# Self-attention heads of a unit on four row groups, the first unit by fp32 products with no packed operands

## The edit

The heads of a unit are now those whose features lie in four different 32-row groups of the projections (the head numbering is permuted in the tiles, the values and the result). The masked queries then keep 8 rows of each group, and one fp32 product of 32 rows serves one head, so that the products of different heads stand on different row groups. All 16 row tiles of the first unit and 12 of the second are made this way (`lead_tiles`), two to an instruction of VectorE. The transposed scores of the first unit (steps 0 to 3) are fp32 products too (`direct_scores`), and its packed operands are never loaded. In steps 0 to 4 the maxima are subtracted by 16 small bfloat16 products a step (`less_max`) where they used to be rows of Q9. The maxima are now split by GpSimd before they are transposed, the second half of x2 moves from VectorE to GpSimd, one part of each split from GpSimd to ScalarE, the row tiles of steps 0 to 5 become 0, 4, 5, 5, 5, 5 beside four pairs of lead tiles, and the stores and loads of the packed operands are fewer.

```diff
+LEAD_GROUPS = LEAD // 4
+DIRECT_STEPS = TB
+BY_ROWS = tuple(range(TB + 1))
...
-        mneg = sb("mneg", [MU, P])
-        mparts = R0[0:MU, 4096:4096 + UNITS * 3 * P // 2].bitcast(BF16).rearrange("p (u i c) -> p u i c", u=UNITS, i=3)
+        mrest = sb("mrest", [P, MU])
+        mparts = sb("mparts", [P, 3, MU], BF16)
+        mrows = R0[0:3 * MU, 4096:4096 + UNITS * P // 2].bitcast(BF16).rearrange("p (u q) -> p u q", u=UNITS)
+        row_of = sb("row_of", [3 * MU, MU], BF16)
...
+        q_d = nc.dram_tensor("q_d", (B, 3, HD, HG, 4, SEQ), BF16).ap()
+        k_d = nc.dram_tensor("k_d", (B, 3, HD, HG, 4, SEQ), BF16).ap()
...
+        K_0, Q_0, MASK_1, V_0, K_1, Q_1, V_1 = range(1, 8)
+        tiles_of = [0, 4, 5, 5, 5, 5] + [4] * (TB * UNITS - 5)
+        first_tile = [min(LEAD + sum(tiles_of[:st]), MU * UNITS) for st in range(TB * UNITS + 2)]
+        max_step = {2: 1}
+        for u in range(2, UNITS):
+            max_step[TB * (u - 1) + 1] = u
...
+            sp.wait_ge(parts_ready, 1)
+            store_parts(0, k_d, kparts)
+            sp.wait_ge(parts_ready, 2)
+            store_parts(0, q_d, qparts)
+            sp.wait_ge(x2_ready, TB)
+            sp.wait_ge(x2_pool, 2 * TB)
             load_packed(0, 1)
-            store_queries(0, 2)
-            store_queries(0, 3)
-            load_packed(0, 0)
             load_packed(0, 2)
-            load_max(0)
+            sp.wait_ge(parts_ready, 3)
+            store_parts(1, k_d, kparts)
+            sp.wait_ge(parts_ready, 4)
+            store_parts(1, q_d, qparts)
+            load_max(1)
             load_packed(0, 3)
-            sp.wait_ge(k_parts, 2)
-            for hg in range(HG):
-                store_keys(1, hg)
-            sp.wait_ge(q_parts, 2)
-            store_queries(1, 0)
-            store_queries(1, 1)
-            load_max(1)
-            store_queries(1, 2)
-            store_queries(1, 3)
             load_packed(1, 0)
...
+            pool.wait_ge(vc_ready, 1)
+            for t in range(TB, T):
+                pool.wait_ge(ld_slots[t // 2], 32)
+                for k in range(2):
+                    me.link(g.tensor_scalar(got0[:, t, k, :], got0[:, t, k, :], gate[0][:, k, t:t + 1], None, ALU.mult))
+                    ins = g.tensor_tensor(x2[:, t, :] if k else x1[:, t, :], got0[:, t, k, :], x1[:, t, :], ALU.add)
+                    ins.then_inc(x2_pool, 1)
+                    if k == 0:
+                        pool.wait_ge(x2_pool, 2 * (t - TB) + 1)
...
+            def split_maxima(u):
+                pool.wait_ge(s1_max, maxima_through(MU * (u + 1) - 1))
+                if u:
+                    pool.wait_ge(max_tp, u)
+                me.link(g.tensor_copy(mparts[:, 0, :], mcol[:, u, :]))
+                me.link(g.tensor_tensor(mrest[:, :], mcol[:, u, :], mparts[:, 0, :], ALU.subtract))
+                me.link(g.tensor_copy(mparts[:, 1, :], mrest[:, :]))
+                g.tensor_tensor(mparts[:, 2, :], mrest[:, :], mparts[:, 1, :], ALU.subtract).then_inc(max_parts, 1)
+            first_rest_of(kf, krest, kparts, 0, K_0)
+            first_rest_of(qf, qf[:, 0:SEQ], qparts, 0, Q_0)
+            third_part(krest, kparts, 0, 1).then_inc(parts_ready, 1)
+            third_part(qf[:, 0:SEQ], qparts, 0, 2).then_inc(parts_ready, 1)
+            value_bias(0, V_0)
+            first_rest_of(kf, kf[:, SEQ:N], kparts, 1, K_1)
+            first_rest_of(qf, qf[:, SEQ:N], qparts, 1, Q_1)
+            third_part(kf[:, SEQ:N], kparts, 1, 3).then_inc(parts_ready, 1)
+            split_maxima(0)
+            third_part(qf[:, SEQ:N], qparts, 1, 4).then_inc(parts_ready, 1)
+            value_bias(1, V_1)
+            for u in range(1, UNITS):
+                split_maxima(u)
...
-            def negate_max(u):
+            def negate_max(u, at):
                 act.wait_ge(max_tp, u + 1)
-                if u >= 1:
-                    act.wait_ge(max_parts, u)
...
             std_of(2, 2, [0])
             evac_xT(2, V_LN1, [0])
+            std_of(2, 2, [1])
             evac_projection(0, 0)
-            std_of(2, 2, [1])
-            evac_masked(0)
+            act.wait_ge(vc_ready, 4)
             evac_projection(0, 1)
-            for h in range(1, 4):
-                evac_masked(h)
-            negate_max(0)
+            cast_rest(krest, kparts, 0, 1)
             evac_xT(2, V_LN1, [1])
+            cast_rest(qf[:, 0:SEQ], qparts, 0, 2)
+            s.activation(qmask[1], bank(2), ACT.Identity, bias=hmask[:, 1, 1:2], scale=hmask[:, 0, 1:2]).then_inc(qk_ready, 1)
+            evac_values(0)
             evac_projection(1, 0)
             evac_projection(1, 1)
-            act.wait_ge(v_mm, 2)
-            s.copy(vaug[:, TB:T, :, 0:HD], bank(0).rearrange("p (t h d) -> p t h d", t=TB, h=NH)).then_inc(qk_ready, 1)
+            cast_rest(kf[:, SEQ:N], kparts, 1, 3)
+            evac_values(1)
+            s.activation(tmp8[0:1, 0:1], ident[0:1, 0:1], ACT.Exp)
+            cast_rest(qf[:, SEQ:N], qparts, 1, 4)
+            negate_max(0, 0)
...
-            for t in range(T):
+            for t in range(TB):
...
+            dve.wait_ge(x2_ready, TB)
+            stats(x2, 2, 0, again=True)
+            scale_of(x2, xn, 2, 0, again=True)
+            dve.wait_ge(x2_pool, 2 * TB)
+            stats(x2, 2, 1, again=True)
+            scale_of(x2, xn, 2, 1, again=True)
+            dve.wait_ge(qk_mm, 2)
+            dve.wait_ge(vc_ready, 3)
+            v.tensor_scalar(qmask[0], bank(2), hmask[:, 0, 0:1], hmask[:, 1, 0:1], ALU.mult, ALU.add).then_inc(vc_ready, 1)
+            def lead_row_max(k):
+                q, pair = k // 2, k % 2
+                u, t = q // TB, q % TB
+                dve.wait_ge(s1_mm, k + 1)
+                v.tensor_reduce(mcol[:, u, :].rearrange("p (h t) -> p h t", t=TB)[:, 2 * pair:2 * pair + 2, t],
+                                ps[:, 4 + 2 * pair:6 + 2 * pair, :], AX.X, ALU.max).then_inc(s1_max, 1)
...
-            for n in range(LEAD):
-                row_max(n)
-                if n < MU and n % 3 == 2 and n // 3 < TB:
-                    scale_tile(x2, xn, TB + n // 3, again=True)
-                if n == MU:
-                    add_value_bias(0)
-            n = LEAD
+            for k in range(2 * LEAD_GROUPS):
+                lead_row_max(k)
             for st in range(TB * UNITS + 1):
-                for i in range(4):
-                    if i == 3 and st % TB == 2 and st >= 6:
-                        u = st // TB - 1
-                        normalize(u, u % HG, u // HG, ring_bank("out", u))
-                    if n < MU * UNITS:
-                        row_max(n)
-                        n += 1
+                for n in range(first_tile[st], min(first_tile[st] + 3, first_tile[st + 1])):
+                    row_max(n)
...
-            def first_row_tile(r):
-                h, t = r // 4, r % 4
-                pe.wait_ge(qk_ready, masked[h])
-                ring_free("row", r)
-                m.matmul(bank(ring_bank("row", r)), qmask[h][:, t * P:(t + 1) * P], kf[:, 0:SEQ],
-                         start=True, stop=True).then_inc(s1_mm, 1)
-            def max_transpose(u):
-                pe.wait_ge(s1_max, MU * (u + 1))
-                ring_free("max", u)
-                tp(ps[0:MU, ring_bank("max", u), 0:P], mcol[:, u, :], P).then_inc(max_tp, 1)
+            def lead_tiles(k):
+                q, pair = k // 2, k % 2
+                u, t = q // TB, q % TB
+                if k >= 2:
+                    pe.wait_ge(s1_max, k - 1)
+                for h in (2 * pair, 2 * pair + 1):
+                    rows = slice(32 * h, 32 * h + 32)
+                    ins = m.matmul(bank(4 + h), qmask[u][rows, t * P:(t + 1) * P], kf[rows, 0:SEQ], start=True, stop=True)
+                ins.then_inc(s1_mm, 1)
+            def max_rows(u, at):
+                pe.wait_ge(max_parts, u + 1)
+                m.matmul(ps[0:3 * MU, at, 0:P], mparts[:, :, :].rearrange("p i c -> p (i c)"), ident[:, :].bitcast(BF16)[:, 1::2],
+                         start=True, stop=True).then_inc(max_tp, 1)
+            def direct_scores(kt):
+                if kt:
+                    pe.wait_ge(s2_exp, 2 * kt)
+                for h in range(4):
+                    rows = slice(32 * h, 32 * h + 32)
+                    m.matmul(bank(h), kf[rows, kt * P:(kt + 1) * P], qmask[0][rows, :], start=True, stop=False)
+            def less_max(u, pair):
+                pe.wait_ge(max_neg, u + 1)
+                for h in (2 * pair, 2 * pair + 1):
+                    for t in range(TB):
+                        ins = m.matmul(ps[:, h, t * P:(t + 1) * P], row_of[:, TB * h + t:TB * h + t + 1].to_broadcast([3 * MU, P]),
+                                       mrows[:, u, :], start=False, stop=(t == TB - 1))
+                ins.then_inc(s2_mm, 1)
...
+                by_rows = st in BY_ROWS
+                depth = KQ if by_rows else KM
                 if idx >= 2:
                     pe.wait_ge(s2_exp, idx - 1)
```

(162 more changed lines are left out.)

101 lines of the change are left out of this document (46 added, 55 removed).

## What the kernel has to compute

```python
x = x + tanh(g_ffn[0]) * L0_ffn(layernorm(x))      # the kernel calls the result x2
nx = _ln(x, g_ln1, b_ln1)
q, k, v = heads(nx @ W_sq + b_sq), heads(nx @ W_sk + b_sk), heads(nx @ W_sv + b_sv)
s = jnp.einsum('bhqd,bhkd->bhqk', q, k) * SCALE
p = jax.nn.softmax(s, axis=-1)
so = merge(jnp.einsum('bhqk,bhkd->bhqd', p, v)) @ W_so + b_so
```

## Baseline

| | |
|---|---|
| time, median of three runs | 426.26 us (425.38 to 430.41) |
| profiled execution, span | 422.2 us |
| TensorE busy | 374.8 us (89%) |
| VectorE busy | 265.5 us (63%) |
| ScalarE busy | 204.3 us (48%) |
| GpSimd busy | 119.6 us (28%) |
| share of the chain that ended last | TensorE 44%, VectorE 14%, DMA 9%, ScalarE 6% |
| time of the first fp32 row tile | 115.69 us into the span |
| first step of the main loop | 138.65 us into the span |

### Its profile

How to read it: one execution, slowest core, us unless ns; L and a number is a source line. 1 busy time by engine, 2 the same in 40 slices (tenths; PEclk the granted TensorE clock), 3 DMA queues, 4 the chain that set the end, 5 groups by cost and what they waited for, 6 DMA issues and landing times.

```text
span 422.2 us, 7074 instructions
## 1 busy us (share of the span) xinstructions
PE 374.8 (89%) x2658; PEld 214.9 (51%) x2658; DVE 265.5 (63%) x682; ACT 204.3 (48%) x326; POOL 119.6 (28%) x160
## 2 busy tenths in 40 slices
PE   7799899899898899999998899986997899889960
PEld 2577548794344223232322576553575424577960
DVE  5536772232889888988833787536369666874427
ACT  4231512320324676776688497663825444655300
POOL 4210178753233537001110000020000056562351
PEclk9999599999999999999999999999999999899995
DMA  5499711414066564000000000002999877331242
GB/s 117 117 112 290 256 50 43 133 43 124 10 142 190 138 170 113 2 3 1 4 1 2 0 2 0 2 0 88 383 326 292 264 237 235 123 106 39 54 98 53
DMA packets 35877, 46.03 MB, mean 109 GB/s; under 512 B 4778, under 2 KB 21682, under 8 KB 35844
## 3 DMA queue, kind: packets, MB, share of 16 engines
q1 hardware_dynamic: 33156, 38.57, 32.7%
q0 software_dynamic: 2688, 7.02, 5.9%
HBM read 31.67 MB, written 13.78 MB: 108 GB/s over the span
## 4 chain that ended last, share of the span: by engine, by line
PE 44%; DVE 14%; DMA 9%; ACT 6%; issue 5%; POOL 3%; SPq 2%; DVEq 0%; POOLq 0%; ACTq 0%
PE ps L1743 7%; PE ps L1493 6%; PE ps L1729 6%; PE ps L1704 5%; PE ps L2042 4%; PE ps L2071 3%; PE ps L1848 2%; DMA R<-h_d,srow 2%; PE ps L1662 2%; PE ps L1857 2%; PE ps L1648 2%; DVE st L1027 1%; ACT R L843 1%; PE ps L1992 1%; DMA y_d<-R 1%
## 5 line engine op out<-in xcount | busy, mean ns | idle before, releaser
L1298 DVE TENSOR_REDUCE early<-ps 128x1 f32<-128x512 f32 x128 | 81.4, 685 | 9.9 <-PE ps L1704 6.6
L808 ACT ACTIVATE R<-ps 128x1024 f32<-128x1024 f32 x64 | 62.5, 1019 | 20.9 <-PE ps L1729 20.0
L1493 PE MATMUL ps<-ident,R 128*77 128x128 f32 (+1 forms) x216 | 33.0, 287 | 7.6 <-DVE R L1083 1.8
L1704 PE MATMUL ps<-R 72*128 72x512 bf16 x112 | 38.1, 381 | 0.9 <-DVE early L1298 0.8
L1493 PEld LDWEIGHTS ps<-ident,R 128*77 128x77 f32 (+1 forms) x216 | 24.8, 148 | 26.9 <-issue 9.9
L1729 PE MATMUL ps<-R 75*128 75x512 bf16 x128 | 37.4, 379 | 1.1 <-DMA R<-R 1.0
L652 POOL DMA_INDIRECT R<-h_d,srow x16 | 16.8, 1048 | 70.8 <-DMA h_d<-ff 63.9
L1743 PE MATMUL ps<-R,vaug 128*9 128x512 f32 x256 | 33.5, 595 | 0.6 <-ACT R L808 0.6
L1497 PE MATMUL ps<-early,ones_b 128*128 128x512 bf16 (+1 forms) x102 | 27.6, 418 | 1.6 <-POOL ident L524 1.6
L1704 PEld LDWEIGHTS ps<-R 72*128 72x128 bf16 x112 | 10.8, 96 | 31.5 <-DVE early L1298 20.9
L569 POOL DMA_INDIRECT disp_d<-R,srow x16 | 16.3, 1018 | 30.8 <-DVE srow L1203 26.2
(11 more groups left out here) (341 smaller groups left out, 729.9 us busy)
## 6 DMA issues: line engine op xcount, KB each, us to landing
R<-in_L_ffn_W_dram SPq DMA_DIRECT2D x1, 6144.0 KB, 19.6
h_d<-R SPq DMA_DIRECT2D x12, 256.0 KB, 3.4
q_d<-R SPq DMA_DIRECT2D x24, 96.0 KB, 1.9
R<-k_d SPq DMA_DIRECT2D x24, 96.0 KB
R<-q_d SPq DMA_DIRECT2D x8, 288.0 KB
R<-in_L_ffn_w_dram SPq DMA_DIRECT2D x1, 2048.0 KB, 18.1
h_d<-ff SPq DMA_DIRECT2D x6, 256.0 KB, 2.8
disp_d<-R SPq DMA_DIRECT2D x1, 1032.0 KB, 13.4
```

Source lines behind the costliest of these rows:

```text
L808: s.activation(probs[idx % 4], ps[:, 2 * (idx % 2):2 * (idx % 2) + 2, :].rearrange("p b t -> p (b t)"), ACT.Exp, scale=QK_SCALE).then_inc( ...
L1298: v.tensor_reduce(mcol[:, u, col:col + 1], bank(ring_bank("row", n)), AX.X, ALU.max).then_inc(s1_max, 1)
L1493: return m.transpose(dst, src, ident[0:k, 0:k])
L1704: m.matmul(bank(ring_bank("row", n)), Q9[0:KQ, b, h, t * P:(t + 1) * P], K9[0:KQ, b, h, :], start=True, stop=True).then_inc(s1_mm, 1)
```

## Expected

TensorE was taken as the main loop's limit, VectorE close behind. An 8 us earlier loop start, less 5 to 9, plus 1 for cheaper maxima, was read favourably as 3 us less: 423.3 us, between 416.5 and 429.5.

## On the chip

Slower: a run takes 5.0% more time than it did.

The changed kernel takes 453.27 us (median of four runs, 446.76 to 455.94) against 428.05 us for the kernel before on the same chip: a ratio of 1.0495 on record, with a 95% interval of 1.0372 to 1.0618.

A forecast was written before the change was run, and what follows sets the result against it.

The forecast's parts named there:

- The start of the row tiles: Ahead of the loop: GpSimd's half of x2 ends late, so the first row tile comes 2 us later, at 118.
- The overlap on row groups: Strongest way to the other side: products on different row groups do not overlap, costing some 15 us, 438 us in all.
- A pair alone: Ahead of the loop: two row tiles on two row groups should cost TensorE as much as one, 0.86 us.
- The loop's start: Sixteen row tiles and the split of the maxima put the main loop's start near 130.5, 8 us earlier.
- a pair of tiles: Ahead of the loop: VectorE sets the pace of the row tiles, at some 1.3 us a pair.
- Steps 0 to 5: First six steps of the main loop: 16.9 us before, should take 22 to 26.
- The small products: Sixteen in each of five steps, estimated at 0.06 to 0.11 us each, 1 to 1.8 us a step, 5 to 9 in all.
- the direct products: First unit's fp32 score products in the loop: 0.9 us a step, or 3.4 if row groups do not overlap.
- the cheaper maxima of the later units: Later units in the main loop: their cheaper maxima gain 1 us.

The follow-up runs named there:

- spread loads: Changed kernel with only its packed-operand loads split into 3 transfers of 24 rows and 9 of 8 rows a unit; 435.40 us, ratio 1.0183.
- the one with the earlier wait filled: Changed kernel plus 24 filler products behind the first two head projections, where TensorE idled waiting for the second half of x2; 455.04 us, ratio 1.0668.

## Looking back

### Why the prediction was wrong

The prediction was 423.3 us, a gain of 3 us, within 416.5 to 429.5. The changed kernel took 453.3 us, 4.9% more than the kernel before by the ratio on record.

**The main cause was left out of the sum: the loads of the packed operands.** The prediction has no term for them; the description of the change only calls them fewer. That is the step that failed. They are 576 KB a unit as before, but the change gave each an outermost dimension of 3, a broadcast of three copies. The DMA engines then stood at a share of 0.19, three of sixteen, and 75 to 79 GB/s; 576 KB (589,824 bytes) at 79 GB/s is 7.5 us a load, and five of them filled 158 to 198 us. With nothing but these transfers cut in pieces of 24 and 8 rows the changed kernel took 435.4 us, 1.018 times the kernel before instead of 1.049. With nothing but these transfers put into the kernel before, that one took 455.3 us, 1.059 times. By the ratios 3.1 of the 4.9 per cent, some 13 us, are gone with the slow loads, and they bring 5.9 per cent where nothing else is changed. The second figure is not their price in the changed kernel, since the kernel before loads its first unit too, ahead of the loop: its loop then started 14 us later. The Trainium skill, "DMA: Bandwidth & Descriptors", in "Why a DMA increments its semaphore by 16 and not by 1", says that the number of engines is the largest one up to 16 that divides the slowest dimension of both sides, and its "Rules for kernel authors" name a leading broadcast of few copies as the case to avoid. The trace agrees: 3 copies, a share of 0.19.

**The clock was not foreseen, and to hold it up alone gains nothing.** The profile shows TensorE at 0.50 from 146.5 to 191 us, busy for 44.40 of 44.40 us, and one is led to put the loss down to that. In this run that is where the time went: step 6 began 75.1 us after the first x2 operation, against 60.8 with spread loads, and TensorE waited for no load in between. But with 27 filler products that held the clock at 1.00 until 180 us the kernel took 452.9 us, the same: TensorE then waited for a load, 6.3 us of a transfer of 12.6, and fell to half clock in that wait. Two limits lay one over the other, and to lift the upper one showed the lower. With the loads mended alone, the clock stayed at 1.00 through the loop without any filler. Where TensorE was made to wait 7.7 us at the loop's start with fast loads, the clock stood at half for 24 us and cost 5 to 8 us beside the wait. What a stretch of 44 us would have cost with fast loads was not run, so how the 13 us divide between the wait and the clock is not shown. The Trainium skill, "TensorE: Matmul & The Clock Gate", section "What's actually happening", says that the default state is throttled and that activity releases it. That is only half borne out here: 44 us of a TensorE that was never idle did not release it.

**The start of the row tiles: 2 us late was forecast, 5 us it was.** Counted from the first x2 operation on VectorE (103.60 before, 104.52 after) the first row tile stands at 12.1 us before and at 17.2 after. GpSimd takes 0.60 and 0.45 us for its two operations and needs sixteen of them, 9.6 us, and VectorE waits 5.66 us for the last. The prediction had the price of one operation (0.78) and did not multiply it by the count.

**The overlap on row groups, which was the way to lose 15 us, is real.** Four fp32 products of 32 rows on four row groups took 1.14 us at full clock, where one product of 128 rows takes 0.86. A pair alone took 1.13, less than two times 0.86 but not the 0.86 of the prediction. With VectorE as the limit the loop started 15.4 us after the first row tile, where it was 22.96 before.

**The loop's start: 8 us earlier was forecast, 2.4 it was** (32.6 us after the first x2 operation against 35.05), 3 us of the difference through the late row tiles. The rest lies between the first tile and the loop, 15.4 us where 12.5 were forecast (14.4 where filler products kept the clock up there). In the profile with spread loads VectorE took a pair of tiles in 1.4 us on average, where 1.3 were forecast, and 2.1 us passed from the last maximum of the unit to the first direct product.

**Steps 0 to 5: 22 to 26 us were forecast.** With fast loads and full clock they took 28.1 us (131.72 to 159.86), 17.0 before (138.65 to 155.67). The small products stand at the cheap end of the estimate: sixteen in 1.06 us, 0.07 each. What was sized too low are the direct products (1.1 us for the four) and the two first steps, which with their lead tiles took 11 us, among them a wait of 1.31 us for VectorE. So without the slow loads the sum would have read 2.4 us gained and 11.1 lost, some 9 us slower; measured was 1.8%, some 8 us. The change is a small loss even with fast loads. How these 8 us divide is read from two profiles, since no run took a part of steps 0 to 5 out with fast loads. The 1 us that the prediction gave the cheaper maxima of the later units was 0.4: from step 6 to the last value products it is 74.4 us before and 74.0 with spread loads.

**What stays open.** Why the clock fell at 146.5 us in the changed kernel, at 143 in the one with the earlier wait filled, and not at all in the one with spread loads, whose products and short waits are the same ones. No wait of TensorE for a load stands ahead of either fall. Nor is it known why it stayed at half for 44 us there and for 24 in the run where it was let fall. And every kernel has one profile: the mean granted clock of the other runs (0.912 to 0.929 in the changed kernel, 0.925 to 0.946 with spread loads) doesn't say where it was low.

### What to carry to other kernels

When a change gives the operands of a DMA another layout, price the transfer by its outermost dimension as well as by its bytes: a broadcast of three copies in front took 576 KB from well hidden to 7.5 us each. And where a profile shows two limits over one stretch, here a halved clock and a DMA share of exactly 3 in 16, ask of each what the other would cost alone, since the table of waits shows nothing of the lower one. A large transfer that is issued ahead of a small one delays it: with the clock held up by filler products, the 12 KB of maxima took 12.6 us to land behind the packed operands.

### What the runs showed of the hardware

TensorE can be busy for 44.4 us without a gap at a granted clock of 0.50 (1.2 GHz). When it had fallen in a wait at the loop's start, it came back after 20 us with the old mix of products and after 24 us with the new one; in the run without the small products three such stretches took 3 to 10 us. An idle wait of 4.5 to 8.2 us at the loop's start or in the loop was followed by half clock each of the six times that one was seen, so that a wait for a DMA cost more than its length (13 us for one of 7.7). Four fp32 products of 32 rows on four row groups take 1.14 us together, two of them 1.13. Three DMA engines carry 79 GB/s from HBM to SBUF.
